# Attention and ternary feed-forward block: interleaved scratch rows, later norms, eight accumulator banks for the last tiles, four rotated-tile buffers

## What was changed

Seven things change. (1) K and Q scratch has the two halves of a rotated row interleaved, so that k_run and q_run are loaded in one transfer each, where it was four each. (2) The ring of rotated tiles has four buffers (was two). (3) The first cosine and sine tables are loaded ahead of the third weight block. (4) The y ring has six buffers, and a residual load is issued four tiles ahead. (5) During attention VectorE's norms and quantisations follow three steps behind the step of their piece. (6) After attention the order is F11, O12 to O15, then T and F of 12 to 15; all eight PSUM banks serve in turn. (7) In that part ScalarE applies the norms (but those of F11 and F15) and the last of the three rounding operations.

```diff
@@ module level
+NY, NROT = 6, 4
-PIECES += _ff(11) + _o(12) + _o(13) + _t(12) + _ff(12) + _t(13)
-for _g in range(14, NT):
-    PIECES += _o(_g) + _ff(_g - 1) + _t(_g)
-PIECES += _ff(NT - 1)
+PIECES += _ff(11) + _o(12) + _o(13) + _o(14) + _o(15) + _t(12) + _ff(12) + _t(13) + _ff(13)
+PIECES += _t(14) + _ff(14) + _t(15) + _ff(15)
+TAIL = NOVER + 2
+BANK = [p % 2 if p < TAIL else (2 + p - TAIL) % 8 for p in range(len(PIECES))]
+BEFORE = [max((r for r in range(p) if BANK[r] == BANK[p]), default=None) for p in range(len(PIECES))]
+TAILN = [(g, 0) for g in range(12, NT)] + [(g, 1) for g in range(12, NT - 1)]
@@ build_nc
-    k_scr = ap(nc.dram_tensor("k_scr", [4, 2, 128, S], BF16, kind="Internal"))
+    k_scr = ap(nc.dram_tensor("k_scr", [4, 128, 2, S], BF16, kind="Internal"))
-    q_scr = ap(nc.dram_tensor("q_scr", [4, 2, 128, 2048], BF16, kind="Internal"))
+    q_scr = ap(nc.dram_tensor("q_scr", [4, 128, 2, 2048], BF16, kind="Internal"))
-            krot = [sbp(f"krot{i}", [128, 1024], BF16) for i in range(2)]
+            krot = [sbp(f"krot{i}", [128, 1024], BF16) for i in range(NROT)]
-        y = [sb(f"y{i}", [128, 1024], F32) for i in range(4)]
+        y = [sb(f"y{i}", [128, 1024], F32) for i in range(NY)]
+        banks = [pFl[0], pFl[1], half(pSC[0], 0), half(pSC[0], 1), half(pSC[1], 0), half(pSC[1], 1), pAV, pSM]
+        def bank_of(p):
+            return banks[BANK[p]][:, :]
@@ pool_prog
             xload(1)
+            csload(0)
             wkload(2)
-            csload(0)
@@ kv_load
-                for b in range(4):
-                    h, e = b // 2, b % 2
-                    r = slice(((j % 2) * 2 + h) * 32, ((j % 2) * 2 + h + 1) * 32)
-                    sy.dma_start(out=k_run[bi][b * 32:(b + 1) * 32, 0:n * 128],
-                                 in_=k_scr[j // 2, e, r, 0:n * 128]).then_inc(s_kr[bi], 16)
-                    sy.dma_start(out=q_run[bi][b * 32:(b + 1) * 32, :],
-                                 in_=q_scr[j // 2, e, r, sl * 512:(sl + 1) * 512]).then_inc(s_kr[bi], 16)
+                rows = slice((j % 2) * 64, (j % 2) * 64 + 64)
+                sy.dma_start(out=k_run[bi][:, 0:n * 128],
+                             in_=k_scr[j // 2, rows, :, 0:n * 128].rearrange("p e c -> (p e) c")
+                             ).then_inc(s_kr[bi], 16)
+                sy.dma_start(out=q_run[bi][:],
+                             in_=q_scr[j // 2, rows, :, sl * 512:(sl + 1) * 512].rearrange("p e c -> (p e) c")
+                             ).then_inc(s_kr[bi], 16)
@@ out_moves
-                if kind == "F" and h == 0 and 4 <= g + 2 < NT:
-                    xo_load(g + 2)
+                if kind == "F" and h == 0 and NY <= g + 4 < NT:
+                    xo_load(g + 4)
@@ ready (TensorE)
-                if p >= 2:
-                    wait_taken(te, p - 2)
+                if BEFORE[p] is not None:
+                    wait_taken(te, BEFORE[p])
@@ act_prog
+            def tail_norm(g, k):
+                sc.wait_ge(s_rstd[k], g + 1)
+                sc.activation(col(g, k, 2), col(g, k, 0), ACTF.Identity, scale=col(g, k, 3)).then_inc(s_nb, 1)
+                sc.wait_ge(s_nb, 2 * TAILN.index((g, k)) + 1)
+                sc.activation(col(g, k, 2), col(g, k, 2), ACTF.Identity, scale=-1.0).then_inc(s_nb, 1)
+                sc.wait_ge(s_nb, 2 * TAILN.index((g, k)) + 2)
+                sc.activation(y[g % NY][:], y[g % NY][:], ACTF.Identity, scale=col(g, k, 3),
+                              bias=col(g, k, 2)).then_inc(s_yo if k else s_yln, 1)
+            def tail_quant(g):
+                sc.wait_ge(s_pc, PIDX[("T", g - 2, 0, 0)] + 1)
+                sc.wait_ge(s_up, g + 1)
+                sc.activation(xq[g % 2][:], uf[g % 2][:], ACTF.Identity, bias=rndb[:, 0:1]).then_inc(s_xq, 1)
-            for p in range(NOVER, len(PIECES)):
-                if ON_ACT[p]:
-                    take(p)
-                rstd_after(p)
+            rstd_after(PIDX[("F", 11, 1, 0)])
+            for g in range(12, NT):
+                rstd_after(PIDX[("O", g, 1, 0)])
+                tail_norm(g, 0)
+                if g >= 14:
+                    take(PIDX[("T", g - 2, 0, 0)])
+                if g >= 13:
+                    tail_quant(g - 1)
+            tail_quant(NT - 1)
+            for g in range(12, NT):
+                if g + 2 < NT:
+                    take(PIDX[("T", g + 2, 0, 0)])
+                rstd_after(PIDX[("F", g, 1, 0)])
+                if g < NT - 1:
+                    tail_norm(g, 1)
@@ dve_prog, rope
-                if n >= 2:
-                    v.wait_ge(s_kst[n % 2], 16 * (n // 2))
+                if n >= NROT:
+                    v.wait_ge(s_kst[n % NROT], 16 * (n // NROT))
@@ dve_prog, quant
                 v.wait_ge(s_yln, g + 1)
+                if g >= 14:
+                    v.wait_ge(s_xq, g - 1)
...
-                v.wait_ge(s_up, g + 1)
-                if g >= 2:
-                    v.wait_ge(s_pc, PIDX[("T", g - 2, 0, 0)] + 1)
-                v.tensor_scalar(xq[g % 2][:], uf[g % 2][:], -RND, None, op0=ALU.add).then_inc(s_xq, 1)
+                if g < 12:
+                    v.wait_ge(s_up, g + 1)
+                    if g >= 2:
+                        v.wait_ge(s_pc, PIDX[("T", g - 2, 0, 0)] + 1)
+                    v.tensor_scalar(xq[g % 2][:], uf[g % 2][:], -RND, None, op0=ALU.add).then_inc(s_xq, 1)
@@ dve_prog, main loop
                 for p in (DONE[s - 1] if s else []):
                     if p < 160:
                         rope_after(p)
-                    else:
-                        norm_after(p - 1)
+                for p in (DONE[s - 3] if s >= 3 else []):
+                    norm_after(p)
...
             copy_av(len(ITERS) - 1)
+            for p in DONE[NSTEP - 1]:
+                take(p)
+                stats(p)
             scale_av(len(ITERS) - 1)
-            for p in DONE[NSTEP - 1] + list(range(NOVER, len(PIECES))):
+            for p in DONE[NSTEP - 3] + DONE[NSTEP - 2] + DONE[NSTEP - 1]:
+                norm_after(p)
+            for p in range(NOVER, len(PIECES)):
                 if not ON_ACT[p]:
                     take(p)
                     stats(p)
-                norm_after(p - 1)
-            norm_after(len(PIECES) - 1)
+                if PIECES[p - 1][:3] == ("F", 11, 1):
+                    norm(11, 1)
+                if PIECES[p - 2][0] == "O" and PIECES[p - 2][1] >= 12 and PIECES[p - 2][2] == 1:
+                    quant(PIECES[p - 2][1])
+            norm(NT - 1, 1)
```

More of the change, by code:

```diff
@@ L127, in build_nc @@
         epsb = sb("epsb", [128, 1], F32)
+        rndb = sb("rndb", [128, 1], F32)
         maskb = sb("maskb", [128, 256], BF16)
@@ L169, in build_nc @@
         s_rc, s_rs, s_re, s_krot = sem("s_rc"), sem("s_rs"), sem("s_re"), sem("s_krot")
-        s_kst, s_vst = sems("s_kst", 2), sems("s_vst", 2)
+        s_kst, s_vst = sems("s_kst", NROT), sems("s_vst", 2)
         s_kr, s_vr = sems("s_kr", 2), sems("s_vr", 2)
@@ L173, in build_nc @@
         s_cp, s_ln, s_rec, s_an = sem("s_cp"), sem("s_ln"), sem("s_rec"), sem("s_an")
-        s_xo = sems("s_xo", 4)
+        s_xo = sems("s_xo", NY)
         s_bn, s_mv, s_l, s_rstd = sems("s_bn", 2), sems("s_mv", 2), sems("s_l", 2), sems("s_rstd", 2)
-        s_yln, s_uf, s_up, s_xq, s_yo = sem("s_yln"), sem("s_uf"), sem("s_up"), sem("s_xq"), sem("s_yo")
-        s_out = sems("s_out", 4)
+        s_nb, s_yln, s_uf, s_up, s_xq, s_yo = sem("s_nb"), sem("s_yln"), sem("s_uf"), sem("s_up"), sem("s_xq"), sem("s_yo")
+        s_out = sems("s_out", NY)
         block = es.enter_context(nc.Block())
@@ L249, in rot_store @@
                 dst = (k_scr if kind == "K" else q_scr)[q, :, :, i * w:(i + 1) * w]
-                sy.dma_start(out=dst.rearrange("e p c -> p e c"),
-                             in_=krot[n % 2][:, 0:2 * w].rearrange("p (e c) -> p e c", e=2)
-                             ).then_inc(s_kst[n % 2], 16)
+                sy.dma_start(out=dst, in_=krot[n % NROT][:, 0:2 * w].rearrange("p (e c) -> p e c", e=2)
+                             ).then_inc(s_kst[n % NROT], 16)
             def v_store(i):
@@ L272, in kv_load @@
                     last = 2 * sl + 1
+                    for b in range(NROT):
+                        sy.wait_ge(s_kst[b], 16 * (8 // NROT) * (last + 1))
                     for b in range(2):
-                        sy.wait_ge(s_kst[b], 16 * 4 * (last + 1))
                         sy.wait_ge(s_vst[b], 16 * (sl + 1))
@@ L290, in xo_load @@
             def xo_load(g):
-                if g >= 4:
-                    sy.wait_ge(s_out[g % 4], 16 * (g // 4))
+                if g >= NY:
+                    sy.wait_ge(s_out[g % NY], 16 * (g // NY))
                 else:
@@ L296, in xo_load @@
                         sy.wait_ge(s_vst[b], 16 * 4)
-                        sy.wait_ge(s_kst[b], 16 * 32)
-                sy.dma_start(out=y[g % 4][:], in_=x_own[g * 128:(g + 1) * 128, :]).then_inc(s_xo[g % 4], 16)
+                    for b in range(NROT):
```

(59 more changed lines are left out.)

## What the kernel has to compute

```python
x = L0_attn_x                                  # [4, 4096, 1024]
qkv = einsum('bsi,oi->bso', x, W_qkv)          # Q, K, V, 16 heads of 64
Q, K = apply_rope(Q), apply_rope(K)
attn = softmax(causal(Q @ K.T / 8))
x = layernorm(x + (attn @ V) @ W_o.T)
x_int = clip(round(x / scale), -127, 127)
x = layernorm(x + (x_int * scale) @ (ternary - 1).T + bias)
```

## The kernel as it stood

| | us |
|---|---|
| median of 3 runs | 975.21 (973.65 to 976.38) |
| the profiled execution | 974.39 |
| its span on the slowest core | 972.9 |
| spans of the 8 cores | 962.6 to 972.9 |
| TensorE busy | 882.0 (91%) |
| ScalarE busy | 614.9 (63%) |
| VectorE busy | 411.5 (42%) |

### Its profile

How to read it: one execution, slowest core, us unless ns; L and a number is a source line. 1 busy time by engine, 2 the same in 40 slices (tenths; PEclk the granted TensorE clock), 3 DMA queues, 4 the chain that set the end, 5 groups by cost and what they waited for, 6 DMA issues and landing times.

```text
span 972.9 us, 18983 instructions; the slowest of 8 cores (962.6 to 972.9 us)
## 1 busy us (share of the span) xinstructions
PE 882.0 (91%) x6052; PEld 366.2 (38%) x6052; DVE 411.5 (42%) x863; ACT 614.9 (63%) x789; POOL 20.8 (2%) x42
## 2 busy tenths in 40 slices
PE   3949999987999999999999997999999999998674
PEld 1415554433443343334533332333333333333231
DVE  1223432564445344423444334344443444443665
ACT  1213333665777777777777777578888888887111
POOL 4000000000000000000000000000000000000000
PEclk9979999998999999999999999899999999999788
DMA  9976545734382337223374627031441432301211
GB/s 130 143 153 152 142 117 129 163 93 128 100 164 72 109 105 181 66 76 120 99 144 136 162 98 214 25 93 44 136 136 44 136 75 97 120 26 44 87 46 63
DMA packets 52802, 106.20 MB, mean 109 GB/s; under 512 B 7011, under 2 KB 37859, under 8 KB 49124
## 3 DMA queue, kind: packets, MB, share of 16 engines
q1 hardware_dynamic: 47236, 83.92, 29.5%
q0 software_dynamic: 5472, 21.07, 13.5%
HBM read 96.67 MB, written 29.36 MB: 130 GB/s over the span
## 4 chain that ended last, share of the span: by engine, by line
PE 76%; DMA 7%; DVE 6%; ACT 5%; issue 4%; SPq 1%; POOL 0%; DVEq 0%; ACTq 0%; POOLq 0%
PE pSC L415 14%; PE pAV L438 14%; PE pFl L375 11%; PE pSM L443 11%; PE pFl L371 7%; PE pFl L396 6%; PE pFl L383 6%; PE pFl L387 5%; ACT exp_b L514 4%; DMA cs_b<-sinb 3%; DMA k_scr<-krot 2%; DMA q_run<-q_scr 1%; PE pFl L400 1%; DMA q_scr<-krot 1%; PE pFl L393 1%
## 5 line engine op out<-in xcount | busy, mean ns | idle before, releaser
L514 ACT ACTIVATE exp_b<-pSC 128x1024 bf16<-128x1024 f32 (+2 forms) x576 | 517.2, 951 | 158.5 <-PE pSC L415 158.3
L438 PE MATMUL pAV<-exp_b,v_run 128*64 128x512 bf16 (+7 forms) x1280 | 221.4, 355 | 16.1 <-DVE avc L650 7.7
L443 PE MATMUL pSM<-exp_b,ones_v 128*64 128x512 bf16 (+7 forms) x1280 | 212.6, 344 | 0.0
L415 PE MATMUL pSC<-q_run,k_run 64*128 64x512 bf16 (+7 forms) x1280 | 181.0, 347 | 13.8 <-DMA q_run<-q_scr 6.5
L371 PE MATMUL pFl<-x_T,w_k 128*128 128x512 bf16 x512 | 125.4, 387 | 13.9 <-DMA x_T<-x_kvT 12.0
L375 PE MATMUL pFl<-w_v,x_T 128*128 128x512 bf16 x512 | 125.3, 387 | 12.7 <-ACT kraw L474 12.7
L438 PEld LDWEIGHTS pAV<-exp_b,v_run 128*64 128x64 bf16 x1280 | 73.8, 109 | 118.2 <-issue 89.3
L415 PEld LDWEIGHTS pSC<-q_run,k_run 64*128 64x128 bf16 x1280 | 57.5, 93 | 154.8 <-issue 150.3
L396 PE MATMUL pFl<-w_fT,xqT 128*128 128x512 bf16 x256 | 76.6, 414 | 11.9 <-DVE xqT L605 6.6
L443 PEld LDWEIGHTS pSM<-exp_b,ones_v 128*64 128x64 bf16 x1280 | 72.8, 110 | 24.2 <-issue 0.7
L375 PEld LDWEIGHTS pFl<-w_v,x_T 128*128 128x128 bf16 x512 | 45.7, 99 | 81.2 <-issue 36.5
(11 more groups left out here) (54 smaller groups left out, 442.6 us busy)
## 6 DMA issues: line engine op xcount, KB each, us to landing
x_T<-x_kvT POOLq DMA_DIRECT2D x8, 1024.0 KB, 9.5
k_scr<-krot SPq DMA_DIRECT2D x32, 256.0 KB, 2.6
v_scr<-v_stg SPq DMA_DIRECT2D x8, 1024.0 KB, 5.1
y<-x_own SPq DMA_DIRECT2D x16, 512.0 KB, 5.0
k_run<-k_scr SPq DMA_DIRECT2D x32, 256.0 KB, 4.1
v_run<-v_scr SPq DMA_DIRECT2D x8, 1024.0 KB, 6.6
out<-y SPq DMA_DIRECT2D x16, 512.0 KB, 2.9
k_run<-k_scr SPq DMA_DIRECT2D x32, 192.0 KB, 3.4
```

Source lines behind the costliest of these rows:

```text
L415: mm = te.matmul(pSC[u % 2][:, e * 512 + off:e * 512 + off + nc_], k_run[bi][r, t * 128:(t + 1) * 128], q_run[bi][r, c0:512], start=True, ...
L438: te.matmul(pAV[hh * 64:(hh + 1) * 64, c0:512], v_run[bi][:, t * 128 + hh * 64:t * 128 + (hh + 1) * 64], exp_b[u % 4][:, hh * 512 + off:hh ...
L443: mm = te.matmul(pSM[hh * 64:(hh + 1) * 64, c0:512], ones_v[:], exp_b[u % 4][:, hh * 512 + off:hh * 512 + off + nc_], tile_position=(0, hh ...
L514: sc.activation(exp_b[u % 4][:].rearrange("p (e c) -> p e c", e=2)[:, :, 0:w], pSC[u % 2][:].rearrange("p (e c) -> p e c", e=2)[:, :, 0:w] ...
```

## A guess before measuring

The prediction took TensorE to bound the kernel until the last softmax unit ends at 899 us, with a 74 us chain of rounds behind it. Savings of 18 us (end), 11 (start) and 7 (middle) sum to 36: 939 us, between 929 and 953.

## Measured

Faster: a run takes 3.3% less time than it did.

The kernel after takes 941.98 us (median of 4 runs, 939.18 to 945.10), against 975.21 us for the kernel before in the same comparison: ratio 0.967 (95% interval 0.9644 to 0.9695), 33 us less. The profiled execution took 942.5 us, with a span of 940.9 us on core 2, its slowest.

The account below looks back on a forecast made before the run.

Parts of the forecast that it names:

- the end: After attention: 57 us instead of 74, up to 4 less if the clock holds; 18 us saved.
- the start: Start of the kernel: the 12.7 us hole closes but for 1 to 3 us; 11 us saved.
- the middle: During attention: delayed norms, earlier residual rows and single loads together save 7 us.
- eight banks let all four projections be issued at once: End: with eight banks all four output projections are issued at once; part of the 18 us saved.
- ScalarE's share: End: norm and rounding partly move to ScalarE; VectorE's share, some 40 us, fits under TensorE's work.
- 5 at the low clock: End: some 5 us of TensorE's time at the low clock, within the 57 us.
- closing chain: End: the chain from the last matmul, 966.3 us, to the end at 972.9 stays, 6.6 us.
- the earlier cosine and sine tables: Start: the tables land a few microseconds earlier; counted with four rotated tiles in the 11 us saved.
- the norms' delay: Middle: norms no longer wait for ScalarE's statistics; with earlier residual rows, removes most of the 7.7 us copy wait.
- single loads of k and q: Middle: two loads instead of eight may take 2 of the 6.5 us TensorE waits on q.
- most of the 7.7 us: Middle: share of TensorE's wait for the copy of the accumulators that delayed norms and earlier residual rows remove.
- The strongest way to be slower: Late single loads and held takes cost 1.5 us per 32 iterations, low clock throughout end 20 us: about 985 us; slower 0.03.

## Review

### Why the prediction was right

**Main cause.** The kernel takes 33 us less for two reasons. In the end, the four output projections now stand together ahead of everything that depends on their norms, so TensorE has work whose inputs are ready while the other engines norm and round the first tiles. This order is worth 11.8 us of the 17.6 us saved there (with the old order put back, over the same eight banks and with the same work on each engine, the end takes 69.4 instead of 57.6 us). In the start, four buffers for rotated tiles instead of two let the ropes go on while a store is stuck behind the input loads, which closes a hole of 6.6 to 12.7 us, depending on the core (with two buffers put back it is there again, 12.0 us on the slowest core, and the kernel takes 952.98 us, ratio to before 0.9751 instead of 0.967).

**The sum.** The forecast was 18 us in the end, 11 us in the start and 7 us in the middle, 939 us. Measured by stretches, as medians over the cores: 17.6, 10.7 and 3.1 us, and 941.98 us. The term that was mis-sized is the middle. By the slowest core of each kernel it is 17.8, 17.3 and -3.1 us: there the middle gained nothing, and the start more than forecast. That the terms for the end and the start came out to half a microsecond is in part luck, as the next paragraphs show: the end has mostly the wrong causes beside the right size, and the start was read from one core, whose hole is deeper than the median one.

**The end, by cause.** The prediction said that eight banks let all four projections be issued at once and that ScalarE's share relieves VectorE, and added the new end up. Its terms held: 3 us until the first matmul (3.7 on the slowest core), 34 us of wide matmuls, 8 of transposes and handoffs and 5 at the low clock, 47 together (38.1 us of TensorE's time and 7.6 us of waits for ScalarE's evictions, 45.7 together), and 6.6 us of closing chain (6.6). Its reasons, the banks and ScalarE's share, were mostly wrong. With the end back on two banks it takes 57.0 us, 0.7 more; with the norms and last rounding back on VectorE 57.6 us, 1.3 more. Two banks suffice for the projections since VectorE empties a bank faster than TensorE fills one: it takes one in 0.69 us and its statistics in another 0.69 us, where eight matmuls take 1.73 us, and TensorE waited 0.9 us for a bank in 64 projection matmuls. ScalarE's share fits the same picture, for VectorE is busy only 45.5 of 57.7 us with everything on it. Both were put back in the new order and one at a time; the new order with two banks and without ScalarE's share was not run. What remains between the 73.9 us of before and the 69.4 us with the old order, 4.5 us, was not split by a run: it holds the eight banks in the old order, and the transposed tile T11, which VectorE now takes ahead of the last scaling (TensorE's wait for it is 3.5 to 3.9 us, was 4.9 to 5.5 us). In the traces it shows as 2.7 us of waits and 2.2 us of matmul time (medians).

**The clock in the end.** The prediction counted about 5 us at the low clock. On the slowest core the kernel before ran its last 74.0 us at a mean granted clock of 0.80 and needed 45.6 us of TensorE's time for 186 matmuls; the same 186 in the new order (with the norms on VectorE) needed 38.9 us at 0.91. Seen by matmuls, eight take 3.57 us at the 1.2 GHz level and 1.89 us at the 2.4 GHz level. In the kernel before the slow ones come where TensorE waited 3.1 to 3.7 us for a rounded tile, did eight short transposes, and waited another 2.4 to 3.2 us for the eviction, and right behind attention. In the kernel after, the eight behind each wait of 1.4 us took 1.89 us on every core. Behind its one wait of 3.4 us, which follows 64 projection matmuls at the full clock, they took 1.89 us on five cores and 3.34 to 3.40 us on three, so the wait ahead does not settle the level by itself. The order thus also gave back matmul time: by medians over the cores 4.8 us beside 8.6 us of waits, between the two slowest cores 7.0 us. In the kernel after, the low clock is left, on the slowest core, only where TensorE stands still behind attention. From the last copy of the accumulators to the end it reads:

```profile
884.70:888.40 3.70, 0.00 (x0) 0.14 (x2) 3.49 (x7) 1.71 (x4) 0.00 (x0) 0.80 0.02 4
888.40:895.00 6.60, 6.55 (x19) 2.46 (x19) 2.19 (x5) 0.00 (x0) 0.00 (x0) 0.60 0.45 160
895.00:911.00 16.00, 14.09 (x71) 6.55 (x70) 14.55 (x25) 7.84 (x18) 0.00 (x0) 1.00 0.08 33
911.00:934.40 23.40, 17.42 (x94) 8.36 (x96) 15.17 (x26) 15.39 (x28) 0.00 (x0) 1.00 0.10 41
934.40:941.00 6.60, 0.00 (x0) 0.00 (x0) 2.46 (x4) 1.09 (x3) 0.00 (x0) 0.78 0.43 174
```

(columns: window, length, busy us of TensorE, weight loads, VectorE, ScalarE, POOL, then the granted clock, DMA share, GB/s). TensorE idles 3.7 us, F11 then runs at 0.60, and everything behind it at 1.00. The forecast's 5 us at the low clock were a little high: the 19 matmuls of the second row took 6.55 us, and at the 1.73 us for eight that its other feed-forward pieces show, 0.22 us each, they would need 4.1, so the low clock costs 2.4 us here. On core 5 of the same execution F11 ran at the full clock (1.89 us for eight) behind a wait of 3.5 us, and the first feed-forward matmuls behind the transposition took 3.38 us for eight instead, 1.5 us more than on this core. The Trainium skill, TensorE: Matmul & The Clock Gate, "What's actually happening", has it that "the default state is throttled, and activity releases the throttle"; the trace of this core agrees, with 0.60 behind the gap and 1.00 behind F11, and that of core 5 shows that a gap of 3.5 us does not always bring the low level back.

**The start.** The prediction read the hole as the slow second store reaching TensorE through rope, raw tiles and ScalarE, and forecast that four buffers pass it but for 1 to 3 us. That held: TensorE's wait of 12.7 us for ScalarE's raw tile became 0.5 us. The 12.7 us, though, are the slowest core's; the median of the eight is 8.9 us. The 10.7 us that the start gave by medians are 9.1 us of waits and 1.9 us of matmul time, which the sum did not count: the granted clock up to the first copy was 0.96 to 0.98, depending on the core, and is 1.00. With two buffers put back both are there again (26.7 us of waits against 16.6, clock 0.95 to 0.98). It credited the earlier cosine and sine tables with a part; with the tables put back behind the third weight block the first copy of the accumulators came only 1.5 us later, which is within the spread of kernels with the same start. The chain of waits fits this: with two buffers and early tables the first rope ran 3.4 us earlier, and the store that it feeds still landed at 58 us, while the DMA engines were full (DMA share 1.04 from 49 to 62 us in either kernel, the input loads in flight).

**The middle.** Forecast were 5 us from the norms' delay and earlier residual loads, and 2 us from single loads of k and q. The failed step is the one that turned a wait of TensorE into time saved. The delay does cut TensorE's wait for the copy of the accumulators from 8.0 to 4.0 us, but with the delay undone the middle takes the same 711.5 us and the kernel 942.03 us, ratio 0.9654 against 0.967. The delayed norm holds something else on VectorE: TensorE now waits 2.7 to 3.1 us for one of the mask operations on the exponentials, where it waited at most 0.7 us (0.5 with the delay undone). And "most of the 7.7 us" was half. The premise was off too: VectorE waits longer for ScalarE's statistics than before (39.5 against 31.0 us on core 5; 31.2 with the delay undone). And TensorE's wait for q did not fall with two loads instead of eight (median 6.2 against 6.75 us): a load of k that took 4.1 us for each of four parts takes 6.5 us as one, and a load of q 7.3 us, where each part took 3.8 (medians on core 5). Where the 3.1 us of the middle come from stays open; the single loads and the six residual buffers were not run alone, and the middles of the kernel after spread by 10 us over the cores, so that it is not shown that the middle got shorter at all. (The residual rows are loaded four tiles ahead; six, as the prediction has it, is the number of buffers.)

**The strongest way to be slower** (late single loads, held takes, and a low clock throughout the end) did not occur: on the slowest core the clock was 1.00 from 895 to 934 us of the end's 885 to 941, and the waits for q stayed as they were.

### What to carry to other kernels

When a pipeline drains at the end of a kernel, put all work that has no pending input ahead of all work that has one, before adding buffers or moving work between engines: here the order was worth 11.8 us, and in the new order the extra banks 0.7 and the second engine 1.3. A ring that feeds a store must be deep enough for the slowest store in flight, which at the start is the one behind the input loads (24 us here, against a few later), not the usual one. And a wait that the view of waits shows on the bounding engine is not the price of its removal: 4.0 us of waits for the copy of the accumulators came back in over half as other waits and moved no time that the runs can show, while in the end 8.6 us fewer waits brought 4.8 us of matmul time with them. The sum of all waits and the busy time of the same matmuls, before and after, tell which it is.

### What the runs showed of the hardware

ScalarE took 1240 ns for a norm of 128x1024 in f32, with scale and bias as columns, where VectorE took 807 ns for the same, and 1142 ns for the rounding into bf16, where VectorE took 694 ns:

```profile
L517 ACT ACTIVATE y<-y,mst 128x1024 f32<-128x1024 f32 x7 | 8.7, 1240 | 0.7
L523 ACT ACTIVATE xq<-uf,rndb 128x1024 bf16<-128x1024 f32 x4 | 4.5, 1142 | 0.0
```

So moving the eleven operations took 8.4 us of operations from VectorE (its busy time in the end fell by 7.6 us, from 45.5 to 37.9) and put 13.2 us on ScalarE, with another 3.5 us for the small operations that make the bias. The Trainium skill, ScalarE: Activation LUTs, "What ACT_TABLE_LOAD costs", gives about 280 ns plus 0.833 ns per column for an activation whose bias is a column, an estimate of 1133 ns here; the rounding agrees with its 1142 ns, and the norm, whose scale is a column as well, is one more operand of some 93 ns by the same section, 1226 ns, beside its 1240 ns.

A store of 256 KB to HBM, which takes 2.6 us in the median of all 32 of the kernel before and 4.2 us in the kernel after, took 21 to 26 us while the input loads ran. It landed at nearly the same moment (58.0 and 58.6 us) whether it was issued at 33.8 us, with two buffers and early tables, or at 37.2 us, in the kernel before.
